# Attention operands stacked in 49 rows a head instead of 64, and the next sublayer's weights loaded behind the first stacked rows

### Which function is being tuned?

```python
def heads(t):
    return t.reshape(B, S, 16, 16).transpose(0, 2, 1, 3)

def attend(x, source, wq, wk, wv, wo, ...):        # 4, 6, 7, 9 differ in scale, mask and biases
    xn = layernorm(x)
    q, k, v = heads(xn @ wq + bq), heads(source @ wk + bk), heads(source @ wv + bv)
    scores = einsum('bhqd,bhkd->bhqk', q, k) * scale   # masked by order (6, 9) or by padding (4)
    y = einsum('bhqk,bhkd->bhqd', softmax(scores), v)
    return x + merge(y) @ wo + bo
```

### What does the change do?

Each half of a stacked tile is used over 49 rows (50 in the padded sublayer) instead of 64: the third block moves from row 48 to row 32, the row for the maximum from 32 to 48, that for the padding bias from 33 to 49. Of the constants, 15 rows of ones and 15 rows of zeros for each half become one row of ones. For the sublayers 4, 6 and 9 the call of `load_weights` in the general loop falls away; it, and for the second group the load of the next context, come after the two `stack` calls of the first sequence.

```diff
@@ turned_attention
+    MROW, PADROW = 48, 49
+    ROWS = 50 if padded else 49
...
-                r = slice(64 * s, 64 * (s + 1))
+                r = slice(64 * s, 64 * s + ROWS)
                 last = nc.tensor.matmul(e.ps[:, banks[s], 0:width(b, t)], a.qs[r, ...], a.ks[r, ...],
...
-                r = slice(64 * s, 64 * (s + 1))
+                r = slice(64 * s, 64 * s + ROWS)
                 last = nc.tensor.matmul(e.ps[:, banks[s], first(b, c):S], a.ks[r, ...], a.qs[r, ...],
...
         vacated(act)
-        act.wait_ge(a.rows_set, BIAS_LOADS + 6 * 16 * no)
-        rows(a.ks, 32, 1, e.units)
-        rows(a.qs, 33, 15, e.units)
-        rows(a.ks, 33, 15, e.zeros)
+        act.wait_ge(a.rows_set, BIAS_LOADS + 4 * 16 * no)
+        rows(a.ks, MROW, 1, e.units)
+        rows(a.qs, PADROW, 1, e.units)
...
-                for x, row, of in ((a.qs, 0, a.q_hi), (a.qs, 16, a.q_lo), (a.qs, 48, a.q_hi), (a.ks, 0, a.k_hi), (a.ks, 16, a.k_hi), (a.ks, 48, a.k_lo)):
+                for x, row, of in ((a.qs, 0, a.q_hi), (a.qs, 16, a.q_lo), (a.qs, 32, a.q_hi), (a.ks, 0, a.k_hi), (a.ks, 16, a.k_hi), (a.ks, 32, a.k_lo)):
...
-        if len(group) > 1:
-            e.load_context(sp, group[1], 0)
-        sp.wait_ge(a.rows_set, BIAS_LOADS + 6 * 16 * (no + 1))
+        sp.wait_ge(a.rows_set, BIAS_LOADS + 4 * 16 * (no + 1))
         for b in range(-1, NB):
             if b + 1 < NB:
                 stack(b + 1, 0)
                 if b == B:
                     e.load_weights(sp, group[1] + 1)
                 stack(b + 1, 1)
+            if b == -1:
+                e.load_weights(sp, group[0] + 1)
+                if len(group) > 1:
+                    e.load_context(sp, group[1], 0)
...
@@ general loop of SyncE
-                load_weights(sp, layer + 1)
+                if layer not in GROUPS:
+                    load_weights(sp, layer + 1)
```

More of the change, by code:

```diff
@@ L832, in pe @@
                     pe.wait_ge(a.prepared, cfg["prepared"] + 2)
-                    pe.wait_ge(a.rows_set, BIAS_LOADS + 6 * 16 * (no + 1))
+                    pe.wait_ge(a.rows_set, BIAS_LOADS + 4 * 16 * (no + 1))
                     if any_causal:
@@ L892, in job_act @@
                 for s in range(2):
-                    act.dma_start(a.qs[64 * s + 32:64 * s + 33, at_slot, place_of_g, :, :].bitcast(F32), a.mrow[2 * s:2 * s + 2, :].bitcast(F32)).then_inc(a.m_moved.sem, 16)
+                    act.dma_start(a.qs[64 * s + MROW:64 * s + MROW + 1, at_slot, place_of_g, :, :].bitcast(F32), a.mrow[2 * s:2 * s + 2, :].bitcast(F32)).then_inc(a.m_moved.sem, 16)
             elif kind == "o":
@@ L1095, in stack @@
             for s in range(2):
-                for x, row, of in ((a.qs, 0, a.q_hi), (a.qs, 16, a.q_lo), (a.qs, 48, a.q_hi), (a.ks, 0, a.k_hi), (a.ks, 16, a.k_hi), (a.ks, 48, a.k_lo)):
+                for x, row, of in ((a.qs, 0, a.q_hi), (a.qs, 16, a.q_lo), (a.qs, 32, a.q_hi), (a.ks, 0, a.k_hi), (a.ks, 16, a.k_hi), (a.ks, 32, a.k_lo)):
                     sp.dma_start(x[64 * s + row:64 * s + row + 16, to, :, :, :].bitcast(F32), of[64 * s:64 * s + 64, m, :].bitcast(F32)).then_inc(landed, 16)
             zeros = e.zeros[0:2, :].rearrange("p (o n) -> p o n", o=1).to_broadcast([2, 8, D])
-            sp.dma_start(a.qs[32:97:64, to, :, :, :].bitcast(F32), zeros).then_inc(landed, 16)
+            sp.dma_start(a.qs[MROW:MROW + 65:64, to, :, :, :].bitcast(F32), zeros).then_inc(landed, 16)
             if padded:
-                sp.dma_start(a.ks[33:98:64, to, :, :, :].bitcast(F32),
+                sp.dma_start(a.ks[PADROW:PADROW + 65:64, to, :, :, :].bitcast(F32),
                              a.padbias[0:2, :].bitcast(F32).rearrange("p (o n) -> p o n", o=1).to_broadcast([2, 4, S])).then_inc(landed, 16)
-        if len(group) > 1:
-            e.load_context(sp, group[1], 0)
-        sp.wait_ge(a.rows_set, BIAS_LOADS + 6 * 16 * (no + 1))
+        sp.wait_ge(a.rows_set, BIAS_LOADS + 4 * 16 * (no + 1))
         for b in range(-1, NB):
```

### What does the profiler show before the change?

The page is one execution under the profiler, slowest core; times in us unless marked ns, Lnnn a source line. Parts: engine busy times, 40 slices in busy tenths (PEclk is TensorE's granted clock), DMA queues, the critical chain, the costliest instruction groups (busy, mean ns, idle before and its releaser), DMA issues.

```text
span 4751.7 us, 52012 instructions
## 1 busy us (share of the span) xinstructions
PE 3795.7 (80%) x16600; PEld 2030.4 (43%) x16600; DVE 2614.2 (55%) x4814; ACT 1938.6 (41%) x2994; POOL 1065.5 (22%) x1073
## 2 busy tenths in 40 slices
PE   6888888888655999996787894888887977877775
PEld 3444444445322444442234563554335644552224
DVE  5868788794332555565564323456653224536775
ACT  5758586682111544452443121444551113432220
POOL 5656566561000000002120231000001320012111
PEclk9989898899855999997887896899996987988896
DMA  2000000001000000003333114333324134310000
GB/s 86 1 1 0 1 0 0 0 0 51 16 0 15 1 0 0 0 1 49 48 47 124 46 46 100 42 42 46 50 28 148 45 77 64 42 29 18 9 0 18
DMA packets 85163, 153.46 MB, mean 32 GB/s; under 512 B 12188, under 2 KB 45964, under 8 KB 83916
## 3 DMA queue, kind: packets, MB, share of 16 engines
q1 hardware_dynamic: 72224, 125.24, 13.3%
q0 software_dynamic: 7488, 20.46, 1.4%
q10 hardware_dynamic: 5228, 5.10, 0.8%
HBM read 78.16 MB, written 16.52 MB: 20 GB/s over the span
## 4 chain that ended last, share of the span: by engine, by line
PE 57%; DVE 16%; issue 11%; DVEq 4%; DMA 4%; ACT 3%; SPq 1%; POOL 1%; POOLq 1%; ACTq 0%
PE ps L1972 6%; PE ps L1195 5%; PE ps L1205 4%; PE ps L824 4%; PE ps L1990 3%; PE ps L386 3%; PE ps L779 3%; PE ps L804 2%; DVE turn_negm L971 2%; PE ps L762 2%; DMA turn_qs<-turn_mrow 2%; DVEq L1341 1%; DVEq L1335 1%; DVE xn L74 1%; PE ps L742 1%
## 5 line engine op out<-in xcount | busy, mean ns | idle before, releaser
L971 DVE TENSOR_REDUCE turn_negm<-ps 128x2 f32<-128x1024 f32 (+3 forms) x512 | 516.4, 1019 | 290.7 <-PE ps L788 160.2
L904 ACT ACTIVATE turn_pt<-ps 128x1024 f32<-128x1024 f32 (+3 forms) x512 | 436.3, 866 | 491.3 <-PE ps L813 225.2
L93 POOL TENSOR_TENSOR vareps<-mv,epsilon 128x4 f32<-128x4 f32 x56 | 12.0, 214 | 1536.1 <-DVE mv L66 1535.0
L1205 PE MATMUL ps<-dist_wt,dist_vp 128*128 128x512 f32 x512 | 275.3, 691 | 84.0 <-DVE ctx_seq L1345 84.0
L779 PE MATMUL ps<-turn_ks,turn_qs 64*128 64x512 f32 (+3 forms) x1024 | 249.2, 483 | 85.8 <-DMA turn_qs<-zeros 44.4
L804 PE MATMUL ps<-turn_qs,turn_ks 64*128 64x512 f32 (+3 forms) x1024 | 222.8, 435 | 100.4 <-DMA turn_qs<-turn_mrow 52.4
L1972 PE MATMUL ps<-mix_wgu,mix_xt 128*128 x624 | 299.1, 603 | 1.9 <-DVE mix_xt L2172 1.9
L1195 PE MATMUL ps<-dist_qa,dist_ka 128*128 128x512 f32 x512 | 282.0, 684 | 14.6 <-DVE dist_x L1322 14.1
L445 ACT ACTIVATE att_p<-att_sd,att_negm 128x512 f32<-128x512 f32 x256 | 185.1, 723 | 235.9 <-DVE att_negm L519 235.2
L386 PE MATMUL ps<-att_pt,att_vp 128*32 128x512 f32 x512 | 266.2, 604 | 0.0
L516 DVE CUSTOM_DVE_ANT_0 att_sd<-ps,decay 128x512 f32<-128x512 f32 x256 | 176.3, 689 | 143.5 <-PE ps L362 141.5
(11 more groups left out here) (509 smaller groups left out, 7584.3 us busy)
## 6 DMA issues: line engine op xcount, KB each, us to landing
turn_qs<-ks SPq DMA_DIRECT2D x192, 128.0 KB
turn_ks<-turn_k_hi SPq DMA_DIRECT2D x128, 128.0 KB
mix_wgu<-in_gu SPq DMA_DIRECT2D x32, 512.0 KB, 10.0
turn_ks<-turn_k_lo SPq DMA_DIRECT2D x64, 128.0 KB
mix_wd<-in_d SPq DMA_DIRECT2D x16, 512.0 KB, 10.4
ctx_seq<-in_ctx_t SPq DMA_DIRECT2D x12, 512.0 KB, 3.9
weights_early<-in_w SPq DMA_DIRECT2D x1, 5772.0 KB, 22.3
weights_early<-in_w SPq DMA_DIRECT2D x1, 4354.0 KB, 13.8
```

The costliest lines, as they stand in the source:

```text
L904: nc.scalar.activation(a.pt[:, (b * CHUNKS + k) % PT, j:j + 2, first(b, c):S], e.ps[:, banks:banks + 2, first(b, c):S], ACT.Exp, scale=cfg ...
L971: nc.vector.tensor_reduce(a.negm[:, g % 2, t, j // 2:j // 2 + 3:2], e.ps[:, banks:banks + 2, 0:width(b, t)], AX, ALU.max, negate=True)\
L1205: nc.tensor.matmul(e.ps[:, NUM[h % 2], :], m.vp[:, h % VBUFS, c, :], m.wt[:, h % 3, c, :], start=(c == 0), stop=(c == C - 1)).then_inc(m.p ...
```

### How fast was the old version?

| | before |
|---|---|
| median of 3 runs | 4767.88 us (4746.19 to 4768.93) |
| the profiled execution's own time | 4753.68 us |
| its span | 4751.7 us |
| granted TensorE clock, mean | 0.868 |
| busy TensorE matmul / VectorE / ScalarE / GpSimd | 80% / 55% / 41% / 22% |
| SyncE's DMA queue | 125.24 MB, 13.3% of 16 engines |
| ScalarE's DMA queue | 5.10 MB, 0.8% of 16 engines |

### What was expected?

The bound was TensorE waiting for the first stacked rows at the starts of sublayers 6 and 9. Gains of 29.5 + 6 less 4 gave about 32 us, hence 4735 us, range 4714 to 4755.

### What happened to the run time?

Faster: a run takes 0.64% less time than it did.

The kernel with the change takes 4723.25 us in the median of 6 runs (4715.67 to 4751.42), against 4760.73 us for the kernel before in 6 runs beside them (4746.19 to 4768.93). The ratio is 0.9936, with a 95% interval of 0.9914 to 0.9958: some 30 us faster by the ratio, 37.5 us between the two medians.

What follows compares the result with a forecast made beforehand.

Steps and rivals of the forecast that it cites:

- the wait is taken from in front of the stack: Starts of sublayers 6 and 9: first stacked rows no longer wait behind `load_weights`; about 15.5 and 14 us gained.
- the spare constants are loaded well ahead of the first stack and were on no path: Constants for the stacked tiles' unused rows, loaded before the first stack: dropping them was given no gain.
- matmuls over 49 rows move the same columns and change nothing: Score matmuls: reading 49 rows instead of 64 moves the same columns, so no change in time was given.
- a shorter idle stretch may return up to 5 us of clock in each of the two groups: After the starts, TensorE ran 20 us at clock 0.50; a shorter gap may return up to 5 us a group.
- weights and context share the DMA with the first row of maxima: After the first stack, weights and context share the DMA with the first row of maxima; cost 2 to 3 us a group.
- The rival: 49-row matmul pairs stop overlapping: 0.2 us more for each of 1,024 pairs, near 4,940 us; slower overall had 0.07.

### Why the prediction came out as it did

The prediction gave 4735 us, from a sum of about 32 us with one main cause: SyncE stood in front of the first stacked rows until the mixture's last sums (its tail) had let `x` go. The kernel measured 4723.25 us, some 30 us faster by the ratio. The cause that was named brought that gain: the new order of SyncE's queue made the two starts, each the time from the mixture's last scatter to the group's first score matmul, 32.4 us shorter. Beside it two effects that the prediction had set to zero ran against each other and nearly cancelled: 19 us more won at the starts, and 14 to 30 us lost to a lower granted clock. That the total came out so near is luck. The 4735 us also stand on a first median of 4767.88 us from three runs; six runs gave 4760.73 us.

- The step that the wait is taken from in front of the stack, worth 15.5 and 14 us: right. With the order of the queue changed alone, the start fell from 76.6 to 60.4 us in sublayer 6 and from 74.3 to 58.1 us in sublayer 9, and the kernel took 4729.29 us (ratio 0.9943, 0.9929 to 0.9957). This is the main cause of the measured gain: the order by itself brings nearly all of it, while 49 rows and fewer constants with the old order moved nothing that can be measured (4753.93 us, ratio 0.9995, 0.9979 to 1.0012).
- The step that the spare constants are loaded well ahead of the first stack and were on no path: wrong, this step failed. The constants, four transfers of 360 KB a group, ran on ScalarE's queue while the tail's loads were on SyncE's; before the change the tail's load of `ctx_seq` took 16.93 us to land. Without the constants the tail waits 11 us instead of 21 and the keys are ready 10 us sooner in each of the two groups. With the constants loaded again and all else as in the change, the wait of 22 us and the start of 60.4 us came back. So the constants held up the stack not by their own landing but by delaying the tail's loads. That they do so by sharing the DMA engines is read from the trace and was not tried by itself: in the 20 us from 2878 on, the 16 engines were busy 0.94 of the time with the constants, at 143 GB/s, and 0.59 without them, at 169 GB/s. The Trainium skill ("DMA: Bandwidth & Descriptors", section "Queues, rings and completion order") says that the queues of SyncE and ScalarE are rings on the same 16 engines, served in turn. The trace fits that: 16.93 us with the constants against at most 7.2 us without them for loads of 512 KB.
- The step that matmuls over 49 rows move the same columns and change nothing: wrong, the second step that failed. At a given clock the matmuls are no longer. The tile view lists min, median and max in ns, of line 779 before and of line 781 after, as

```profile
L779 PE MATMUL ps<-turn_ks,turn_qs x1024: 269/493/795, 2217.3 to 4223.4; 64*128 64x512 f32 x107, 64*128 64x128 f32 x22, 64*128 64x384 f32 x21, 64*128 64x256 f32 x21
```

```profile
L781 PE MATMUL ps<-turn_ks,turn_qs x1024: 271/493/793, 2216.8 to 4200.5; 49*128 49x512 f32 x64, 50*128 50x512 f32 x43, 49*128 49x128 f32 x22, 49*128 49x384 f32 x21
```

  What changed is how long TensorE runs at the half clock: in sublayer 9 the mean granted clock was 0.87 before, and 0.78 and 0.83 in two profiles of the change. Two kernels that differ in this slice alone took 4691.93 us with 64 rows and 4722.50 us with 49, 31 us apart. Two that have the new order and load all constants, but differ also in the arrangement of the rows, took 4729.29 us with 64 rows and 4751.61 us with 49, 22 us apart. What each kernel won at its two starts (from its profile) and what its median kept of that (against the kernel before, run beside it) tells the kernels apart by rows:

| kernel | rows read | starts shorter by | median shorter by |
|---|---|---|---|
| order of the queue alone, all constants | 64 | 32.4 us | 26.5 us |
| the change, spare rows zeroed by ScalarE | 64 | 59.6 us | 60.6 us |
| the same | 49 | 60.2 us | 30.0 us |
| the change | 49 | 51.1 us | 37.5 us |
| the change, run again | 49 | 52.4 us | 34.2 us |
| the change, all constants loaded again | 49 | 30.5 us | 4.2 us |
| the change, with the old order of the queue | 49 | 20.1 us | 1.8 us |

- The step that a shorter idle stretch may return up to 5 us of clock in each of the two groups: it returned nothing that shows. After 4 us of idle time the next 20.5 us still ran at 0.50, and with the order alone, at 64 rows, sublayers 6 and 7 took 621.2 us from their first score matmul against 618.8 before.
- The step that weights and context share the DMA with the first row of maxima, at 2 to 3 us a group: the size fits in one group of two. With the order alone the stages behind the starts became 2.4 us longer in sublayers 6 and 7 and 0.8 in sublayer 9. Whether that is the sharing was not tried by itself.
- The rival, that a pair of matmuls over 49 rows no longer overlaps, did not come: the first pair takes 0.47 us with 64 and with 49 rows.

The sum that was measured: 32 us from the order and 19 us from the constants at the starts (51 together), less the loss to the clock. That loss, what the starts gave in the table less what the median kept, is 14 and 18 us in the two sets of runs of the change and up to 30 us in the other kernels with 49 rows, against 6 and -1 us with 64 rows. What in a matmul of 49 rows keeps the clock down is open; only the number of rows was varied, and only 49 or 50 against 64.

### What carries over to other kernels?

Look for what stands in front of a wait in an in-order queue: a load that nobody needs yet, but whose buffer is freed late, holds up all behind it, here 16 us twice. Bytes that land well before they are used can still cost time when another queue's load, on the path, moves in the same stretch, here 10 us a group. And a matmul that reads less isn't free: 49 rows in place of 64 saved no matmul time and cost 31 us between two kernels that differ in nothing else. Filling the spare rows with zeros from ScalarE, while it waits, and reading all 64 rows gave the best time of all, 4691.93 us (ratio 0.9877).

### What did the runs show of the hardware that was not expected?

TensorE's granted clock depended on the rows of the score matmuls. In the two kernels that differ in this slice alone, the mean clock of a run was 0.871 to 0.876 with 64 rows in four runs, and 0.860 to 0.868 with 49 in six. In sublayer 9, the same 2392 matmuls took 306.2, 307.0 and 308.1 us in the three kernels with 64 rows (clock 0.86 to 0.87), and 316.7, 316.8, 330.6, 334.5 and 337.7 us in the five profiles with 49 (0.77 to 0.83). With 49 rows the times also spread more: 4713 to 4758 us for the change in ten runs, 4721 to 4739 us for the order alone in six, and 4741 to 4769 us for the kernel before in 29.

With 49 rows the clock stayed at 0.50 for some 28 us in a stretch in which the profile counts TensorE busy 4.00 of 4.00 us in window after window, where the kernel with 64 rows, at the same place, was back at 0.97 in the second window of 4 us. The Trainium skill ("TensorE: Matmul & The Clock Gate", section "Part 1: The HAM clock gate") says that the clock is throttled by default and that activity releases it. The traces agree that it falls to 0.50 where TensorE idles; that stretch with 49 rows shows a busy TensorE whose clock did not come back for 28 us.
